# Graph layer kernel: the first step and the last two steps of the batch loop written out, with another order of work

## The diff under test

- First step: on TensorE the transposes of W1 stand before `g`, those of Wqk and W2 after `z`, and the products of the weights after the transposed z. `z` no longer waits for the transposed W2. VectorE's and ScalarE's parts of this stand between the stages of batch 0 in the same way. VectorE makes `x_lo` of batch 0, and ScalarE two of the four blocks of H. The loads of adjacency and x of batch 1 and of b1 stand ahead of those of W2, gamma, beta and Wqk. The mask by columns is waited for only at the first `w`. The warming products are 14 plus one after each of three blocks, in place of 18.
- Last two steps: after `kT` of batch 14 TensorE makes `y1` of batch 15 before `v` of 14, then `m2` of 15, the first block of S of 14, `y2` of 15 and the other three blocks of S. To make this possible, batch 15 has x1 and y2 in the buffer of z, and some products use other banks.
- Batch 15's weights go from columns to a row and back through TensorE transposes and PSUM. Its result is stored in two halves.
- Steps 1 to 14 of the loop keep their order.

```diff
@@ sync
+            load_adj(1)
+            load_x(1)
+            sp.dma_start(b1_row[:, :], row_of(b1)).then_inc(b1_loaded, 16)
             sp.dma_start(W2_in, ...)
...
-            load_adj(1)
-            load_x(1)
...
+            store_result(LAST - 2)
+            send_row(LAST - 1)
+            send_columns(LAST - 1)
+            store_result(LAST - 1)
+            sp.wait_ge(result_end_ready, LAST + 1)
+            sp.dma_start(out_dram[LAST][:, 2:4, :], result[:, 2:4, :]).then_inc(stored, 16)
+            sp.wait_ge(result_ready, LAST + 1)
+            sp.dma_start(out_dram[LAST][:, 0:2, :], result[:, 0:2, :]).then_inc(stored, 16)
@@ tensor
             def make_z(b):
...
                     pe.wait_ge(W1T_lo_ready, DB)
-                    pe.wait_ge(W2T_lo_ready, 2)
...
+            def last_w_to_row():
+                pe.wait_ge(w_ready, B)
+                for c in range(NB):
+                    last = pe.transpose(bank[w_bank][0:1, cols(c)], w_masked[:, c:c + 1], ident[:, :])
+                last.then_inc(last_w_filled, 1)
+
+            def last_p_to_columns():
+                pe.wait_ge(p_row_ready, B)
+                for c in range(NB):
+                    last = pe.transpose(bank[p_bank][:, c:c + 1], w_row[0:1, cols(c)], ident[0:1, 0:1])
+                last.then_inc(last_p_filled, 1)
...
+            make_m1(0, 0)
+            make_m1(0, 1)
+            transpose_W1()
+            make_g(0)
+            make_z(0)
+            transpose_Wqk()
+            transpose_W2()
+            transpose_z(0)
+            set_up_products()
+            pe.wait_ge(W2T_lo_ready, 2)
+            for c in range(NB):
+                make_y1(0, c)
+            pe.wait_ge(MT_lo_ready, 1)
+            pe.wait_ge(w2beta_ready, 1)
+            make_m1(1, 0)
+            make_m1(1, 1)
...
+            make_m2(LAST - 1)
+            make_g(LAST)
+            make_y2(LAST - 1)
+            make_z(LAST)
+            transpose_x1(LAST - 1)
+            transpose_z(LAST)
+            make_kT(LAST - 1)
+            for c in range(NB):
+                make_y1(LAST, c)
+            make_v(LAST - 1)
+            make_m2(LAST)
+            make_S(LAST - 1, (0,))
+            make_y2(LAST)
+            make_S(LAST - 1, (1, 2, 3))
+            transpose_x1(LAST)
+            make_kT(LAST)
+            make_v(LAST)
+            make_S(LAST, range(NB))
+            last_w_to_row()
+            last_p_to_columns()
@@ vector, the last two steps
...
+            make_y1(LAST, 0)
+            make_y1(LAST, 1)
+            for h in range(2):
+                edges_lo(m2_lo, m2_hi, LAST, m2_bank, m2_hi_ready, m2_lo_ready, h)
+            score(LAST - 1, 0)
+            make_y2(LAST, 0)
+            make_y2(LAST, 1)
+            take_moments(1, LAST)
+            score(LAST - 1, 1)
+            score(LAST - 1, 2)
+            make_x1_end(LAST)
+            score(LAST - 1, 3)
+            make_w(LAST - 1)
+            x1T_low(LAST, 0)
+            x1T_low(LAST, 1)
+            make_max(LAST - 1)
+            make_kT(LAST, 0)
+            make_p_row(LAST - 1)
+            kT_low(LAST, 0)
+            make_kT(LAST, 1)
+            kT_low(LAST, 1)
+            make_y3(LAST - 1)
+            score(LAST, 0)
+            y3_stats(LAST - 1)
+            score(LAST, 1)
+            score(LAST, 2)
+            score(LAST, 3)
+            make_w(LAST)
+            finish(LAST - 1)
+            make_max(LAST)
+            make_p_row(LAST)
+            make_y3(LAST)
+            y3_stats(LAST)
+            finish(LAST)
```

More of the change, by code:

```diff
@@ L169, in graph_kernel, with y1_banks, v_banks, S_banks @@
         block = ctx.enter_context(nc.Block())
+        LAST = B - 1
+        def y1_banks(b):
+            return (4, 5) if b == LAST else y1_bank
+        def v_banks(b):
+            return (6, 7) if b == LAST - 1 else v_bank
+        def S_banks(b):
+            return (6, 7, 2, 3) if b == LAST - 1 else S_bank
+        def x1_of(b):
+            return z[:, :, 0:D] if b == LAST else x1[:, :, :]
+        def y2_of(b):
+            return z[:, :, D:2 * D] if b == LAST else y2[:, :, :]
         def blocks_of(part):
@@ L369, in make_v, with make_S @@
                         last.then_inc(v_filled, 1)
[L371 to L375, removed]
+            def make_S(b, blocks):
+                for c in blocks:
+                    if c == 0:
+                        pe.wait_ge(kT_hi_ready, DB * b + DB)
+                        pe.wait_ge(kT_lo_ready, DB * b + DB)
+                    if b < LAST - 1:
                         pe.wait_ge(rT_lo_ready, HB * (b + 1) + c + 1)
+                    if b == LAST - 1 and c < 2:
+                        pe.wait_ge(v_ready, 2 * b + c + 1)
                     for s, t in ((x1T_hi, kT_hi), (x1T_hi, kT_lo), (x1T_lo, kT_hi)):
                         for d in range(DB):
-                            last = pe.matmul(bank[S_bank[c]][:, :], s[:, d, cols(c)], t[:, d, :],
+                            last = pe.matmul(bank[S_banks(b)[c]][:, :], s[:, d, cols(c)], t[:, d, :],
                                              start=(d == 0 and s is x1T_hi and t is kT_hi),
@@ L406, in make_m1, with transpose_W1, transpose_W2 @@
                 gather_edges(b, x_hi, x_lo, m1_bank, m1_filled, (half,))
[L409 to L423, removed]
-                for k in range(HB):
[L425 to L433, removed]
+            def transpose_W1():
+                pe.wait_ge(W1_loaded, 16)
+                for d in range(DB):
+                    for k in range(HB):
+                        last = pe.transpose(bank[6 + d][:, cols(k)], W1_in[:, k, cols(d)], ident[:, :])
+                    last.then_inc(W1T_filled, 1)
+            def transpose_W2():
+                pe.wait_ge(W2_ready, 1)
+                pe.wait_ge(g_lo_ready, 2)
+                for k in range(HB):
+                    for d in range(DB):
+                        last = pe.transpose(bank[2 + k // 2][:, (k % 2) * D + d * P:(k % 2) * D + (d + 1) * P],
+                                            W2_gamma[:, d, cols(k)], ident[:, :])
+                    if k % 2:
+                        last.then_inc(W2T_filled, 1)
             def transpose_Wqk():
@@ L456, in set_up_products, with warm @@
                 last.then_inc(w2beta_filled, 1)
[L458 to L461, removed]
+            def warm(n):
+                for _ in range(n):
+                    pe.matmul(bank[0][:, 0:P], ident[:, :], ident[:, :], start=True, stop=True)
+            pe.wait_ge(ident_ready, 1)
+            warm(WARMING)
+            pe.wait_ge(ident_bf_ready, 1)
+            for c in range(NB):
+                pe.wait_ge(H_bf_ready, c + 1)
+                for e in range(NB):
+                    last = pe.transpose(bank[HT_bank[e // 2]][:, :].bitcast(BF16)[:, cols(NB * (e % 2) + c)],
+                                        H_bf[:, c, cols(e)], ident_bf[:, :])
+                    if c == NB - 1 and e % 2:
+                        last.then_inc(HT_filled, 1)
+                if c < NB - 1:
+                    warm(1)
+            make_m1(0, 0)
[14 more added lines that the diff above has]
+            make_m1(1, 1)
+            for i in range(1, B - 1):
+                first, prepare = i < B, i + 1 < B
+                make_m2(i - 1)
                 if first:
                     make_g(i)
[L464 to L467, removed]
+                make_y2(i - 1)
                 if first:
                     make_z(i)
[L470 to L473, removed]
+                transpose_x1(i - 1)
                 if first:
                     transpose_z(i)
[L476 to L479, removed]
+                make_kT(i - 1)
+                make_v(i - 1)
+                make_S(i - 1, range(NB))
                 if first:
@@ L575, in finish, with split_W1, copy_WqkT @@
                     act.wait_ge(stored, 16 * b)
[L576 to L592, removed]
+                normalise(2, result, y2_of(b), (0, 1)).then_inc(result_ready, 1)
+            def split_W1():
+                for d in range(DB):
+                    act.wait_ge(W1T_filled, d + 1)
+                    act.activation(W1T_hi[:, d, :], bank[6 + d][:, :], ACT.Copy).then_inc(W1T_hi_ready, 1)
+            def copy_WqkT():
                 for h in range(2):
@@ L603, in split_products @@
                 act.activation(Wv_hi[:, :, :], Wv_in, ACT.Copy).then_inc(Wv_hi_ready, 1)
[L605 to L608, removed]
+            act.wait_ge(x_in[0], 16)
+            act.activation(x_hi[:, :, :], x_raw[0][:, :, :], ACT.Copy).then_inc(x_hi_ready, 1)
+            for c in (2, 3):
+                act.wait_ge(H_bf_ready, c + 1)
+                act.activation(H[0][:, c, :], H_bf[:, c, :], ACT.Copy).then_inc(first_H_copied, 1)
+            copy_first_HT()
+            act.wait_ge(Be_ready, 1)
+            for h in range(2):
+                edges_hi(m1_hi, 0, m1_filled, m1_bank, m1_hi_ready, h)
+            split_W1()
+            g_high(0, 0)
```

(192 more changed lines are left out.)

272 lines of the change are left out of this document (111 added, 161 removed).

## The computation

```python
def hypergraph_conv(x, adj, W, b):
    H = (adj != 0).astype(x.dtype)
    w = adj.reshape(N, -1)[:, :C]                    # first row of adj
    xw = jnp.einsum('ncd,hd->nch', x, W)
    Dn = 1.0 / jnp.einsum('nce,ne->nc', H, w)        # 0 where the sum is 0
    Be = 1.0 / H.sum(axis=1)
    m = Be[:, :, None] * jnp.einsum('nce,nch->neh', H, xw)
    return Dn[:, :, None] * jnp.einsum('nce,neh->nch', H, m) + b

h = layer_norm(relu(hypergraph_conv(x, adj, W1, b1)), gamma, beta)
x = _layernorm(x + (hypergraph_conv(h, adj, W2, b2) + x))

q, k = jnp.split(x @ Wqk, 2, axis=-1)
v = x @ Wv
agg = jnp.einsum('bij,bjd->bid', adj, k * mask[:, :, None])
w = inv_scale * mask * jnp.einsum('bid,bid->bi', q, agg)
out = _layernorm(x + jax.nn.softmax(w, axis=1)[:, :, None] * v)
```

## Baseline

| what | value |
|---|---|
| median of 3 runs | 710.83 us (708.95 to 711.01) |
| the profiled execution, its own time / its span | 709.42 us / 707.5 us |
| TensorE busy, share of the span | 663.6 us, 94% |
| VectorE / ScalarE / GpSimd busy | 582.7 / 349.6 / 207.8 us |
| TensorE's share of the chain that ended last | 87% |
| TensorE busy in 80 to 120 us | 39.82 of 40 us |
| TensorE busy in 0 to 60 us | 44.96 of 60 us |
| TensorE busy in 650 to 707.5 us | 30.76 of 57.5 us |
| granted TensorE clock in 10 to 20, 20 to 30, 30 to 40 us | 0.76, 0.92, 0.91 |
| granted TensorE clock in 670 to 680 us | 0.67 |
| longest waits of TensorE from 620 us on | L332 (transposed x1) for x1: 4.9 us; L305 (y2) for the low part of m2: 1.8 us |

### Its profile

One profiled execution on the slowest core, in us unless ns is written; L12 is line 12 of the kernel. 1 busy time (PEld: TensorE's weight loads), 2 busy tenths in 40 slices (PEclk: granted clock), 3 DMA queues, 4 the chain that ended last, 5 costly groups with the idle time before them and its releaser, 6 DMA issues.

```text
span 707.5 us, 11845 instructions
## 1 busy us (share of the span) xinstructions
PE 663.6 (94%) x4358; PEld 598.8 (85%) x4358; DVE 582.7 (82%) x1561; ACT 349.6 (49%) x681; POOL 207.8 (29%) x184
## 2 busy tenths in 40 slices
PE   6779999999999999999999999999999999999670
PEld 6678898989889898989989898989989898998660
DVE  5676988888898888889898888889898888977643
ACT  3263646455454744555464645545474455534221
POOL 1313333242313324251333324231332425123200
PEclk8999999999999999999999999999999999999986
DMA  8832134142323114233313414232311422000100
GB/s 266 159 105 45 45 97 83 60 102 79 76 69 103 54 60 111 70 75 105 76 44 96 85 60 98 82 75 75 96 55 61 111 69 61 16 32 0 31 0 30
DMA packets 76041, 53.41 MB, mean 75 GB/s; under 512 B 45520, under 2 KB 62800, under 8 KB 75984
## 3 DMA queue, kind: packets, MB, share of 16 engines
q1 hardware_dynamic: 75984, 52.67, 27.7%
HBM read 36.34 MB, written 8.39 MB: 63 GB/s over the span
## 4 chain that ended last, share of the span: by engine, by line
PE 87%; DVE 3%; DMA 1%; issue 1%; ACT 1%; POOL 1%; POOLq 0%; ACTq 0%; DVEq 0%
PE bank L277 16%; PE bank L379 13%; PE bank L322 12%; PE bank L390 11%; PE bank L305 8%; PE bank L296 8%; PE bank L354 6%; PE bank L365 6%; PE bank L339 4%; PE bank L332 2%; DMA w_row<-w_masked 1%; DVE stats L708 1%; POOL gy L1013 0%; POOL rstd L997 0%; DMA p_col<-w_row 0%
## 5 line engine op out<-in xcount | busy, mean ns | idle before, releaser
L994 POOL TENSOR_TENSOR varp<-moments,eps_col 128x4 f32<-128x4 f32 x48 | 10.0, 208 | 290.1 <-DVE moments L717 290.1
L390 PE MATMUL bank<-W2T_hi,wide 128*128 128x256 f32 x512 | 93.9, 282 | 0.8 <-DVE wide L757 0.8
L529 ACT ACTIVATE r<-z 128x512 f32<-128x512 f32 x64 | 40.0, 628 | 95.4 <-DVE z L704 94.2
L322 PE MATMUL bank<-W1T_hi,gy 128*128 128x512 f32 x256 | 84.5, 401 | 2.8 <-DVE W2T_lo L863 2.8
L390 PEld LDWEIGHTS bank<-W2T_hi,wide 128*128 128x128 f32 x512 | 79.9, 190 | 2.1 <-ACT wide L551 1.2
L521 ACT ACTIVATE wide<-bank,Be 128x256 fp32r<-128x256 f32 x128 | 53.5, 471 | 43.2 <-PE bank L277 42.2
L1013 POOL TENSOR_TENSOR gy<-y,gy 128x512 fp32r<-128x512 f32 x32 | 41.2, 1288 | 109.9 <-ACT gy L565 109.9
L692 DVE SCALAR_TENSOR_TENSOR wide<-bank,Be,wide 128x256 fp32r<-128x256 f32 x128 | 54.0, 474 | 21.9 <-ACT wide L521 21.8
L390 PE MATMUL bank<-W2T_lo,wide 128*128 128x256 f32 x256 | 71.9, 281 | 0.0
L565 ACT ACTIVATE gy<-y 128x512 fp32r<-128x512 f32 x32 | 20.2, 632 | 99.0 <-DVE y L798 98.9
L277 PE MATMUL bank<-gy,H 128*128 128x256 f32 x512 | 62.5, 279 | 4.3 <-issue 3.0
(11 more groups left out here) (120 smaller groups left out, 1619.0 us busy)
## 6 DMA issues: line engine op xcount, KB each, us to landing
adj_raw<-in_adj_dram SPq DMA_DIRECT2D x15, 1024.0 KB, 5.6
x_raw<-in_x_dram SPq DMA_DIRECT2D x16, 512.0 KB, 3.9
out_dram<-result SPq DMA_DIRECT2D x16, 512.0 KB, 3.3
row<-in_adj_dram SPq DMA_DIRECT2D x16, 256.0 KB, 4.1
maskrow<-in_nodemask_dram SPq DMA_DIRECT2D x16, 256.0 KB, 3.3
adj_raw<-in_adj_dram SPq DMA_DIRECT2D x4, 256.0 KB, 5.1
y<-in_L_gnn_W_dram SPq DMA_DIRECT2D x1, 512.0 KB, 7.6
v<-in_L_gnn_W_dram SPq DMA_DIRECT2D x1, 512.0 KB, 8.5
```

The lines of the kernel that those rows point to most:

```text
L322: last = pe.matmul(bank[z_bank[c]][:, :], g[:, d, cols(c)], w[:, d, :], start=(d == 0 and g is gy_hi and w is W1T_hi), stop=(d == DB - 1 a ...
L390: last = pe.matmul(bank[y1_bank[c // 2]][:, cols(c % 2, D)], s[:, k, cols(c)], w[:, k, :], start=(k == 0 and s is rT_hi and w is W2T_hi), ...
```

## A guess before measuring

TensorE was taken as busy throughout the middle and idle only in the first 60 us and after 650 us. Gains of 7 us at the start and 10.5 at the end took 17.5 off 710.8: 693.5 us, between 689 and 699.

## Timing with the edit

New time over old: 0.9679, so faster.

The changed kernel takes 688.68 us (median; 687.62 to 689.25), the kernel before 710.92 us in the same session: ratio 0.9679, 95% interval 0.9643 to 0.9714, so 22.2 us faster. The profiled execution took 688.68 us, its span is 686.7 us, so 20.8 of the 22.2 us can be read from the two traces.

A forecast was written before the change was run, and what follows sets the result against it.

The forecast's parts named there:

- The steps between: Steps 1 to 14: order kept and TensorE busy for 39.82 of 40 us, so the middle should not move.
- the filling of the waits behind m2 and y2: End: the four blocks of S of batch 14 fall into waits of 1.8 and 4.9 us, costing the path almost nothing.
- a DMA, for which VectorE waited, delayed the eviction of y1 of batch 15: End: VectorE, held in make_max by the 3.85 us weights DMA, delays y1's eviction, so m2 of 15 begins only at 661.05.
- The start: First 60 us: weights' transposes and products fill TensorE's waits; m2 of batch 0 near 47.5 us, not 54.93; 7 us gained.
- The end, y1 ahead of the scores: End: with y1 of batch 15 before S of 14, m2 of 15 begins at 653 us, 8 us earlier.
- The last weights through TensorE: Behind the last S: small transposes replace DMAs of 1.89 and 1.95 us; 2.5 us less, batch 14's finish takes back 0.5.
- The split store: End: storing the last result in two halves gives 0.5 us at most.
- The strongest way to no gain: Batch 14's weights DMA holds S of 15 back 5 us, halved clock stretches start by 8; about 711 us; given little chance.

## Afterwards

### Why the prediction was too small, and which of its steps failed

**Main cause of the measured 22.2 us.** TensorE has the same work to do (661.0 us busy, 663.6 before) and waits less for operands at both ends of the program: its idle time in the span fell from 707.5 - 663.6 = 43.9 to 686.7 - 661.0 = 25.7 us, 18.2 us less. Its busy time fell by 2.6 us, as more of that work ran at the full clock (mean granted clock 0.991, 0.978 before). Three runs show it. With the first step alone changed the kernel took 703.54 us, 8.3 less than before by the paired ratio (5.8 to 10.9), so the end is worth about the other 13.9. In the end, with all the scores of batch 14 put back ahead of m2 of batch 15 the changed kernel took 696.04 us, 7.4 more. And with the softmax weights of the last batch sent by DMA again it took 693.34 us, 4.7 more. The steps between moved by 0.1 us in 562, as predicted.

**What failed.** Two steps of the prediction did. It put the filling of the waits behind m2 and y2 at "almost nothing" and gave the clock no term at all, where filled waits and other warming products brought back 1.6 us in the end and, on balance, about 1.8 us in the start (1.9 in m1, 1.5 in z, less 1.6 in m2). And it said that a DMA, for which VectorE waited, delayed the eviction of y1 of batch 15, which it did not. The first made the sum too small; the second did not show in the time.

**The start: 7 us predicted, 8.1 in the traces.** Predicted was that the transposes and products of the weights fill TensorE's waits, with `g` 2.5 us earlier, z 4 to 5 and m2 of batch 0 at 47.5 us. `g` came 5.6 us earlier (14.74 for 20.30), z 7.7 and m2 9.65 (45.28 for 54.93). Of the 5.6 us of `g`, 2.8 are the transposes of W2 that no longer stand ahead of it with their wait of 2.2 us, 0.9 the earlier start of m1 and 1.9 its clock. The waits of 2.8 us ahead of z and 3.1 us ahead of the transposed z became 1.5 and none. What was not in the sum is the clock. m1 of batch 0 took 3.8 us, not 5.75; with the old warming put back the changed kernel took 690.52 us, 1.8 more, with m1 at a granted clock of 0.70, not 1.00. z took 5.7 us, not 7.2. In the other direction, m2 of batch 0 stands behind a wait of 2.24 us for the low part of y1 and ran at 0.69: 5.4 us where it took 3.8, which gives back 1.6.

**The end, y1 ahead of the scores: 8 us predicted, 8.3 in the traces, for a reason that was partly wrong.** Right: S of batch 14 stood ahead of y1 of 15 on TensorE, and m2 needs y1. Wrong: that the 3.85 us weights DMA held VectorE and delayed the eviction of y1. The last product of y1 ended at 658.04 us and its eviction began at 658.08; with VectorE's eviction put ahead of its wait for that DMA the kernel before took 714.71 us, 0.45% more. The chain of waits led through the DMA because VectorE's work behind it ended within 0.1 us of the product. What made up the rest is v of batch 14, which the prediction's sum does not name: it moved behind y1 too. v and S took 8.6 us from the first product of v to the first of y1 (643.62 to 652.22), 5.5 of them S. That the total came out near 8 is in part luck. In the changed kernel VectorE does hold y1 a little: half of its products were done by about 638.6 us, but VectorE, with the statistics of batch 15 and kT of batch 14 ahead in its order, began the eviction at 640.50, and from the last product to m2 it took 3.5 us where it took 3.0.

**The scores in the waits of 1.8 and 4.9 us, "almost nothing" on the path: 1.6 us gained.** The place was right: those waits fell to 0.5 and 0.8 us. The mis-sized term is that filling a wait also keeps the clock up. From the transposed x1 to the scores of 15 the kernel before took 9.28 us at a granted clock of 0.75 (between the two levels of 1.2 and 2.4 GHz, so for part of the time at the lower one), the changed kernel 7.65 us at 1.00. With 20 idle products in the 4.9 us wait of the kernel before, and nothing else changed, the same stretch took 7.58 us at 1.00. With the scores put back ahead of m2 in the changed kernel the wait of 4.9 us came back, and the stretch took 9.23 us at 0.76. The Trainium skill, "TensorE: Matmul & The Clock Gate", Part 1, says of this clock that "the default state is throttled, and activity releases the throttle"; these traces agree. The prediction named the clock only as something that could go wrong.

**The last weights through TensorE: 2 us net predicted, 2.5 in the traces.** The way back took 0.42 us of transposes and a copy of 0.17, in place of 1.95 us. That is against the kernel before. Against the changed kernel with the DMAs put back the trace has 5.0 us, as finish and store of batch 14 now fall into this stretch: the weights DMA stands behind the 512 KB store in the queue, is issued 1.7 us after its weights are there, and takes 2.69 in place of 1.89 us.

**The rest.** The split store had 0.5 us at most in the sum, and the stretch from the weighted sum to the end gained 0.4. The terms 8.1, 8.3, 1.6, 2.5 and 0.4, less 0.1 of the middle, are 20.8 us; the sum of the prediction was 17.5. The remaining 1.4 us of 22.2 lie in the choice of the execution. The profiled one of before had m2 and y2 of batch 15 at a granted clock of 1.00, m2 behind a wait of 3.0 us, while with only the first step changed the same order of work behind the same waits had them at 0.69 and 0.70. The later executions of the kernel before spread from 708.83 to 716.22 us, those of the changed kernel from 687.62 to 689.25. The mean granted clock of whole executions goes with this: 0.981 to 0.983 in the four fastest of the kernel before (708.83 to 709.13 us), 0.966 to 0.974 in the six slowest (714.23 to 716.22 us; five of them from a later series, on another chip), 0.990 to 0.993 in the changed kernel. That the clock falls behind these same waits and so spreads the times is likely, but the unprofiled executions have no rows, so it is not shown.

**The strongest way to no gain**, that VectorE's waits for the weights DMA of batch 14 hold the scores of 15 back, did not come about: TensorE waited for 0.3 us ahead of them.

### What to carry to other kernels

Where a program's first and last steps have waits that its steady steps do not, write them out and move independent products of a neighbour batch into them; count both the wait and the work behind it, which may be running at the lower clock: here the work behind a wait of 4.9 us became 1.6 us shorter when the wait was filled. A DMA in the chain of waits is the cause only if nothing else ended at the same moment: compare its end with the last product's before a change rests on it. Look also at what each queue has ahead of a short transfer on the critical path, since with the weights of the last batch sent by DMA in the changed kernel 2.5 us were lost behind a store of the batch before, which nothing on that path needed.

### What the runs showed of the hardware that was not expected

**One execution's clock is not another's.** Behind the same wait of 3.0 us, m2 of batch 15 took 3.97 us at a granted clock of 1.00 in one execution, and 6.75 us at 0.55 in an execution of the kernel with idle products in a later wait, whose work up to there is the same. An estimate from m2 and y2 together: they took 8.0 us in the one execution, 12.2 in the other and 11.1 with only the first step changed, so a single profile can hide 3 to 4 us of a kernel with such waits.

**VectorE held by GpSimd.** In the kernel before, while GpSimd made `x_lo` of batch 0, one of VectorE's instructions for H took 1.92 us, where the others take 0.41 to 0.43:

```profile
5.49 0.43 DVE L665 TENSOR_SCALAR H_bf<-adj_raw 128x512 bf16<-128x512 f32 x1 [3.76 <-DMA adj_raw<-in_adj_dram]
...
5.99 2.46 POOL L989 TENSOR_TENSOR x_lo<-x_raw,x_hi 128x1024 fp32r<-128x1024 f32 x1 [4.44 <-ACT x_hi L580]
...
6.81 1.92 DVE L665 TENSOR_SCALAR H_bf<-adj_raw 128x512 bf16<-128x512 f32 x1 [0.56 <-DMA adj_raw<-in_adj_dram]
```

It ends at 8.73 us, 0.28 after GpSimd's, which had begun first. In the changed kernel VectorE makes `x_lo` itself in 1.22 us, and none of its instructions for H in the first step takes over 0.43. The Trainium skill, "SBUF — State Buffer", section "Who interferes with whom", says that VectorE in a two-port mode and GpSimd contend for a shared pair of ports, that whoever issues first has it for the whole instruction, and that the other "fully blocks". These rows agree in their times; which mode VectorE was in, they do not show.
